# Where the split of the expert weights stands in a two-step schedule: three high parts and two low parts moved from the odd step to the even one

## The diff under test

ScalarE makes the three high parts of a pair's weights one step later: in the even step, ahead of `att_exp`. VectorE makes the low parts 0 and 1 in the even step too, right before low part 2. Expert 0, which is prepared ahead, keeps its place (`k == 0`). The scale itself and the largest entry stay where they are.

```diff
@@ ScalarE, step(q, k)
                 if old.exists(NG):
                     x1_turned(old, 0)
+                if k % 2 == 0 and back.exists(NG) and not (back.known and back.number == 1):
+                    split_weights(back.pair, 0)
+                    split_weights(back.pair, 1)
+                    split_weights(back.pair, 2)
                 if here.exists(NG):
                     att_exp(here)
...
                     norm2(old, 3)
-                if scaled_here(k) and here.exists(NG):
-                    split_weights(here.pair, 0)
-                    split_weights(here.pair, 1)
-                    split_weights(here.pair, 2)
+                if k == 0:
+                    split_weights(0, 0)
+                    split_weights(0, 1)
+                    split_weights(0, 2)
@@ VectorE, step(q, k)
                 if not odd and ready.exists(NG) and not (ready.known and ready.number == 0):
+                    weights_low(ready.pair, 0)
+                    weights_low(ready.pair, 1)
                     weights_low(ready.pair, 2)
                 if here.exists(NG):
                     inverse(here)
...
-                if scaled_here(k) and here.exists(NG):
-                    weights_low(here.pair, 0)
-                    weights_low(here.pair, 1)
+                if k == 0:
+                    weights_low(0, 0)
+                    weights_low(0, 1)
```

## The computation

```python
# attention layer, on h = layernorm(x)
Wh = h @ W
e = leaky_relu(Wh @ a[:256] + swapaxes(Wh @ a[256:], 1, 2), 0.2)
att = softmax(where(adj > 0.5, e, -9e15), axis=1)
x = x + elu(att @ Wh)
# experts, on xt = layernorm(x)
logits = xt @ Wg + bg
top_vals, top_idx = top_k(logits, 2)
gate = zeros.at[rows, top_idx].add(softmax(top_vals))
for each expert: y += gate[:, e] * ((silu(xt @ W1[e]) * (xt @ W3[e])) @ W2[e])
x = x + y
```

## The kernel as it stood

| | |
|---|---|
| time, median of 3 | 899.44 us |
| profiled execution, its own time | 906.31 us |
| span of its trace | 904.6 us |
| PE (TensorE) busy | 800.7 us, 89% |
| DVE (VectorE) busy | 608.7 us, 67% |
| ACT (ScalarE) busy | 367.9 us, 41% |
| POOL (GpSimd) busy | 506.3 us, 56% |

### Its profile

The page is one execution under the profiler, slowest core; times in us unless marked ns, Lnnn a source line. Parts: engine busy times, 40 slices in busy tenths (PEclk is TensorE's granted clock), DMA queues, the critical chain, the costliest instruction groups (busy, mean ns, idle before and its releaser), DMA issues.

```text
span 904.6 us, 23195 instructions
## 1 busy us (share of the span) xinstructions
PE 800.7 (89%) x6536; PEld 691.2 (76%) x6537; DVE 608.7 (67%) x1695; ACT 367.9 (41%) x744; POOL 506.3 (56%) x505
## 2 busy tenths in 40 slices
PE   6798778688885299999999999999999999899993
PEld 5576666566664198898898898989889898789992
DVE  5789988888888664566566565566465575476652
ACT  2566656656563042333343333333333343243330
POOL 4134777877876744555555455455455464464554
PEclk9898999799585599999999999999999999999997
DMA  6254476476363632323333233223233242233221
GB/s 164 66 161 154 153 232 210 123 215 219 104 202 113 229 115 83 107 75 98 103 94 96 80 86 97 78 84 102 70 105 91 59 117 84 65 112 100 76 68 56
DMA packets 76846, 105.02 MB, mean 116 GB/s; under 512 B 20206, under 2 KB 59246, under 8 KB 76786
## 3 DMA queue, kind: packets, MB, share of 16 engines
q1 hardware_dynamic: 56434, 52.63, 21.6%
q0 software_dynamic: 19776, 50.63, 16.5%
q10 hardware_dynamic: 576, 1.07, 0.3%
HBM read 61.50 MB, written 46.45 MB: 119 GB/s over the span
## 4 chain that ended last, share of the span: by engine, by line
PE 30%; DMA 28%; issue 16%; DVE 14%; POOL 5%; ACT 3%; POOLq 1%; SPq 1%; DVEq 1%; ACTq 0%
DMA xs<-out_dram,yidx 12%; DMA out_dram<-xs,yidx 6%; PE bank L1462 5%; PE bank L1463 5%; PE bank L1464 5%; DMA wst<-in_L_ffn_W_dram 4%; PE bank L1357 3%; POOL out_dram L651 2%; PE bank L1489 2%; PE bank L1490 2%; PE bank L1491 2%; DVE wmax L1034 2%; DVE xs L1249 2%; DVE wall L1050 2%; DMA xs<-out_dram,yidx_small 2%
## 5 line engine op out<-in xcount | busy, mean ns | idle before, releaser
L1462 PE MATMUL bank<-rows,wall 128*128 128x256 f16 (+1 forms) x1136 | 300.4, 268 | 7.1 <-DVE xs L1233 7.0
L1464 PE MATMUL bank<-rows,wall 128*128 128x256 f16 (+1 forms) x1136 | 300.2, 268 | 0.0
L1463 PE MATMUL bank<-rows,wall 128*128 128x256 f16 (+1 forms) x1136 | 300.1, 268 | 0.0
L788 ACT ACTIVATE exh<-xs 128x512 f16<-128x512 f32 (+1 forms) x142 | 86.4, 609 | 325.6 <-DVE xs L1233 325.6
L651 POOL DMA_INDIRECT out_dram<-xs,yidx x128 | 129.9, 1015 | 156.5 <-DVE xs L1249 133.8
L642 POOL DMA_INDIRECT xs<-out_dram,yidx x128 | 135.8, 1061 | 80.7 <-DMA out_dram<-xs,yidx 42.6
L589 POOL DMA_INDIRECT disp<-rows,idx x128 | 134.2, 1049 | 54.6 <-issue 54.3
L1249 DVE SCALAR_TENSOR_TENSOR xs<-bank,gate,xs 128x256 f32<-128x256 f32 (+1 forms) x142 | 65.9, 470 | 146.4 <-DMA xs<-out_dram,yidx 124.5
L1489 PE MATMUL bank<-wall,exh 128*128 x540 | 147.3, 273 | 1.7 <-DVE xs L1249 0.8
L1490 PE MATMUL bank<-wall,exh 128*128 x540 | 147.3, 273 | 0.0
L1491 PE MATMUL bank<-wall,uu 128*128 x540 | 147.2, 273 | 0.0
(11 more groups left out here) (206 smaller groups left out, 1157.9 us busy)
## 6 DMA issues: line engine op xcount, KB each, us to landing
wst<-in_L_ffn_W_dram SPq DMA_DIRECT2D x24, 512.0 KB
x1s<-disp SPq DMA_DIRECT2D x36, 260.0 KB, 3.0
xs<-in_x_dram SPq DMA_DIRECT2D x16, 512.0 KB, 5.4
out_dram<-x1s SPq DMA_DIRECT2D x16, 512.0 KB, 5.4
whs<-disp SPq DMA_DIRECT2D x28, 260.0 KB
adjs<-in_adj_dram SPq DMA_DIRECT2D x16, 128.0 KB, 5.7
disp<-rows,idx POOLq DMA_INDIRECT x128, 4.4
xs<-out_dram,yidx POOLq DMA_INDIRECT x128, 2.8
```

What stands on the lines that cost most here:

```text
L1462: v.matmul(dst, hi, xh[:, k, :], start=(k == 0), stop=False)
L1463: v.matmul(dst, hi, xl[:, k, :], start=False, stop=False)
L1464: last = v.matmul(dst, lo, xh[:, k, :], start=False, stop=(k == KD - 1))
```

## On the chip

New time over old: 1.0055, so slower.

The changed kernel takes 902.02 us (median of 20 runs, 899.38 to 912.30), the kernel before 898.12 us (20 runs, 895.30 to 902.21). The ratio is 1.0055 (95% interval 1.0036 to 1.0073): about 4 to 5 us slower (a ratio given here can differ a little from the quotient of the medians). The profiled execution of the changed kernel took 904.0 us, its span is 902.2 us; that of the kernel before took 906.3 us, longer than any of its 20 timed runs, so the two spans must not be compared with each other.

A forecast was written before the change was run, and what follows sets the result against it. VectorE was taken as the fullest engine of the first stage; the 2.9 us gained are spent again in the same step, leaving some 2 us of saved waits: 898 us, between 891 and 906, within 1% at 0.78.

The forecast's parts named there:

- a wait of VectorE that falls away: First stage: VectorE's wait for ScalarE's splits, 0.2 to 0.3 us a pair, some 2 us over seven or eight pairs.
- what the move gained and what it gave back: One pair's even step: scores 2.9 us earlier, spent again because three low parts then follow them, ending at 180.7 us.
- the wait for the load: VectorE's maximum (L1034) waiting for the next weights, 5.8 us in four; claimed to stay, as the third low part hardly moves.
- The step that failed: Even step's scores (L882): without two low parts ahead, begin at 172.32 - 0.39 + 1.31 = 173.2 us, 2.9 us earlier.
- The third low part: VectorE, even step: three low parts of 1.27 us from 176.9 end at 180.7 us, against 181.0 before.
- The high parts: ScalarE's splits, 3.21 us after the turned x1 (174.86): exponentials near 178.1 instead of 177.88, unchanged within 0.2 us.
- The rival that was named: Even steps without the issue time: exponentials 1.5 us later, projections follow, about 10 us, 909 us; slower by over 1%: 0.09.

## Review

### Why the prediction was wrong

The forecast was 898 us, a gain of 1 to 2 us from a wait of VectorE that falls away; measured were 902.02 us against 898.12 us, a ratio of 1.0055 (1.0036 to 1.0073). The time lies inside the range that was given, but on the other side. That the change would stay within 1% came out, though not for the reason given: what the move gained and what it gave back did not cancel.

**The main cause.** Moving the two low parts out of the end of VectorE's odd step made the kernel slower; the high parts need not move for that. With the second stage left out, the kernel before took 325.94 us and the changed one 329.58 us, so the loss is made in the first stage. With the low parts alone moved and the high parts at their old place, the first stage took 0.3661 of the time of the whole kernel before, against 0.3658 for the whole change and 0.3619 for none: the low parts carry the loss.

The two low parts were VectorE's filler: 2.5 us of work that needs neither TensorE nor the next pass of the loop, done just while both got ready. Moved behind the scores, they leave VectorE idle there, and their work stands in full in the chain later, on the engine that limits this stage (busy for 186 of 205 us before). In the profiles of the two first stages, from 55 to 260 us, VectorE idles 1.2 us ahead of its scores before and 5.5 us changed. With the wait for the high parts that the change removes (0.9 us), the wait for the load (7.3 and 7.7 us) and the wait for the exponentials' sums (0.2 and 0.8 us) this is 4.4 us more, of 4.74 us between these two executions. Part of this is shown and part argued: the idle time at the jump of the loop grew by some 2 us in every trace with the low parts moved, but the waits for TensorE change from one execution to the next, and in profiles of the whole kernel VectorE's idle time ahead of the scores is 3.1 and 3.7 us before and 3.6 us changed.

**The step that failed** was the start of the even step's scores: without the two low parts ahead of them they were to begin 2.9 us earlier, near 173.2 instead of 176.11 us. That took the 1.31 us of idle time ahead of the scores as a fixed piece that follows VectorE's last work wherever that ends. It was the rest of a longer stretch, most of which the low parts had covered. In the trace of the changed kernel VectorE was free at 172.2 us and the scores began at 175.27, behind 3.08 us of idle time: 0.8 us earlier by the times of the traces, 1.1 us earlier counted from the end of the routing. With the second stage left out, the same place has 1.1 us before and 3.5 us changed. These idle times are named "issue" and stand at the jump back of VectorE's loop; with that list written out, the time named "issue" is gone. The Trainium skill, in "Runtime: NRT & Kernel Launch", section "Instruction fetch mechanics", says that a taken branch whose target lies outside the fetched window must wait for a fetch before execution goes on. The traces agree with that as far as they go: 3.1 to 3.9 us at the jump where no other work covers it, though none shows the fetch itself. The forecast worked out this step at one pair alone, and that was the only pair with the jump.

The sum had also left out TensorE: in steps without the jump the scores read a broadcast that TensorE makes, and with the second stage left out VectorE waited 1.67 us for it in one such step, in which it had waited for nothing before. So the jump is one case of two. With VectorE's loop written out in both kernels the first stage still rises from 321.34 to 324.01 us; that waits for TensorE make up this loss is argued from the waits in the traces, not shown, and why TensorE was late stays open.

**The third low part** was put at an end near 180.7 us, 0.3 us earlier than before. It ended at 182.57, 1.6 us later, by the same failed step. In that pair the wait for the load, 1.36 us before, was used up and VectorE did not wait for it at all, so part of the delay was absorbed there; with the second stage left out that wait was 7.3 us before and 7.7 us changed from 55 to 260 us, about what was forecast.

**The high parts.** The forecast was that they would leave the exponentials within 0.2 us of their place; they began at 177.14 us in that pair, against 178.1 forecast and 177.88 before. The wait of VectorE for the high parts did go, as forecast, but the gain from it was put at some 2 us over seven or eight pairs. The trace of the kernel before has 0.9 us of it in the six pairs from 55 to 260 us, so this term was about twice too large. The forecast also let the products of the second stage begin at about 276 us; in the trace of the kernel before the first begins at 313.41 us, which changes no term of the sum.

**The rival that was named**, exponentials 1.5 us later and projections behind them for 10 us in all, is not what happened. With the second stage left out, the exponentials of the five even steps without the jump did begin some 3.3 us or more behind their scores, where it was 1.4 to 2.1 us. But in three of the five they began earlier than before, 17.1 to 17.2 us instead of 17.8 to 18.2 us behind the scores of the step before, as the scores themselves were earlier. Copies of about 1.8 us put in front of the exponentials of the kernel before do cost, 0.30% (0.05 to 0.54), so the place is sensitive. But with the high parts one item earlier, so that they fill a wait of ScalarE, the change still costs 0.49% (0.19 to 0.79), and with the high parts back at their old place 0.36% (0.11 to 0.62). The rival looked at another engine's delay: most of what was found is idle time on VectorE itself, ahead of its scores. A small share of the high parts is not excluded; VectorE's wait for the exponentials' sums grew from 0.2 to 0.8 us.

### What to carry to other kernels

In this kernel work that sat in front of an engine's wait and did not depend on it was nearly free, and moving 2.5 us of it away brought the next instruction forward by 1.1 us. Before taking a block out, look at when the releaser of the *next* instruction was ready (its producer's end, or the jump of the loop), and let the next instruction start at the later of that and the engine's own end; idle time named "issue" at a loop's jump is what remains uncovered of it, not a fixed price. When the executions of one kernel spread by more than the change costs, as here by 6.9 us against 4 to 5, time the stage by itself.

### What the runs showed of the hardware

The jump of VectorE's loop, taken once in this kernel, showed 1.0 to 1.3 us of idle time named "issue" when 2.5 us of work stood in front of it (three traces) and 3.1 to 3.9 us when none did (five traces). Writing out VectorE's eight middle steps made the first stage faster by more than that: 325.94 to 321.34 us before and 329.58 to 324.01 us changed, 4.6 and 5.6 us. What gives the rest was not tried; in the traces of the kernel before, 55 to 260 us, VectorE's short idle times ahead of three small results inside its steps (`ve`, `sbits` and `idx`) fall from 2.9 to 0.8 us in sum.
